# The slots of a gated delta rule: values by channel, a second matrix buffer, and another place for the solution steps

## The chip, the cores and the metric

The kernel runs on one core of one Trainium2 chip. The metric is the device time of one execution in microseconds (us), as the median of several runs.

## The reference

Five layers run one after the other on an input of 32 sequences of 256 tokens with 128 features. This case touches only the first, a gated delta rule with 16 heads of 64:

```python
qkvz = x @ W_in
q, k, v, z = jnp.split(qkvz, 4, axis=-1)
...
qkv = conv_general_dilated(qkv, conv_w, padding=[(3, 0)], feature_group_count=3 * KV)   # 4 taps, by channel
qkv = silu(qkv)
...
q = _l2norm(q) * HD ** (-0.5); k = _l2norm(k)
def step(S, inp):
    S = S * exp(gt)
    pred = einsum('bhk,bhkv->bhv', kt, S)
    S = S + einsum('bhk,bhv->bhkv', kt, (vt - pred) * bt)
    o = einsum('bhk,bhkv->bhv', qt, S)
...
y = norm_w * rmsnorm(y) * silu(z)
return y.reshape(...) @ W_o
```

A layer of experts, window attention, full attention and a second mixture of experts follow. They are the same before and after.

## The kernel before, in words

`delta_attention` works on 64 tiles of 128 rows (two sequences of 64 tokens side by side). One tile is one slot of the loop; four slots make a pair of sequences, so every fourth slot starts without carried state (`goes_on(t)` is false there). The loop body has eight slots written out. There is no planner: each engine has its own program, in an order written out by hand, and semaphores tie them together.

What one slot does:

- Projection and convolution. Keys and values get the four taps of the convolution as four matmuls into one bank (`taps`, line 942) with weights that were multiplied by the taps beforehand (`delta_weights`). Queries come by channel: `query_chunks` (line 952) projects them with channels on the partitions, GpSimd does the taps (`convolve`, lines 1414 and 1419). The gate z is one matmul for each half (`gate_tap`, line 969).
- Silu is tanh on ScalarE (`tanh_of`, line 1248; `tanh_q`, line 1261) and (tanh + 1) times the value on VectorE (`silu`, line 1521; `silu_q`, line 1532). The factor of two is carried along and taken out in the norms and in `W_o`.
- Next products. The keys are normalized (`scale_k`), turned (`turn_heads`, line 979), and multiplied with keys and queries (`products`, line 1010); VectorE multiplies by the decays (`product`, line 1577), GpSimd sets the unit diagonal (line 1455), ScalarE casts the key part to bf16 into `mTb` (line 1297).
- Inverse. Levels 0 to 5 build the inverse of the unit triangular matrix, from blocks of 1 to blocks of 32. In each level TensorE multiplies `mTb` by T (`join_a`, line 1049), VectorE masks the result (line 1650), TensorE multiplies it by TT (`join_t`, line 1061), ScalarE copies the new columns (line 1332); `join_tt` (line 1068) turns them.
- Solution of the slot before. Steps x, r1, r2, r3, r4 and o (`solve`, lines 1087 and 1097) apply the finished inverse with two rounds of refinement. Before the change r1 to r4 and o stand one to each level, 1 to 5.
- State (`state`, line 1128; `from_state`, line 1142), the gate (line 1441), the norm and `project_out` (line 991).

The matmul banks are three rings: `proj` of two, `actb` of four (emptied by ScalarE) and `dveb` of two (emptied by VectorE). `act_slot` and `dve_slot` list the uses of a slot in order. A fill waits until the use that held the same bank is done, and the engines take the uses strictly in that order. This, with the order of each engine's program, sets what can start when. In the levels TensorE's program has taps of the values, whole or by halves, between the joins.

## Time and profile before

| | us |
|---|---|
| median of three runs | 5881.12 (5871.13 to 5889.07) |
| the profiled execution | 5861.0 |
| its span in the profile | 5858.9 |
| loop of the delta rule in it | 181.5 to 3356.4 |

Busy time is the time in which an engine has an instruction running, as a share of the span. In a timeline a line is a group of instructions: start, length, engine, source line, operation, and in brackets the idle time before it with what ended it. An fp32 matmul has two records. A matmul's recorded end includes its way through the array, so I take the pitch from the start of one group to the start of the next.

### The profile page before, as it was taken

What the parts mean: (1) busy time and instruction counts of PE and PEld (TensorE: products, weight loads), DVE (VectorE), ACT (ScalarE), POOL (GpSimd) and SP (SyncE); (2) the same over time, 40 slices, a digit from 0 to 9 for tenths busy, and PEclk for the clock granted to TensorE, in tenths of its full rate; (3) what the DMA queues carried; (4) which work ended last, traced back from release to release, by engine and by line L of the source; (5) the groups of instructions that cost most, each with busy time, mean ns of one, the idle gap of its engine ahead of it and who ended that gap; (6) DMA issues with size and microseconds to landing.
All of it is one profiled execution on the core that took longest, in us unless ns stands there. A gap on an engine that the chain in (4) does not pass through costs nothing. (4 is left out here: it accounts for less than half of the span.)

```text
span 5858.9 us, 206322 instructions
## 1 busy us (share of the span) xinstructions
PE 5108.7 (87%) x78381; PEld 3843.9 (66%) x78382; DVE 3575.9 (61%) x6997; ACT 2857.9 (49%) x5746; POOL 2685.7 (46%) x3045
## 2 busy tenths in 40 slices
PE   4999999999999999999999966779997899996596
PEld 3666666666666666667666644656665666665596
DVE  6666666666666666666666655454445666666444
ACT  1555555555555555555555511523333445452275
POOL 5666666666666666666666532410001000004653
PEclk9999999999999999999999967989999999996598
DMA  3000000000000000000000012200000000001124
GB/s 115 21 25 24 25 25 24 25 25 26 25 25 26 25 26 25 25 26 23 25 24 25 21 37 51 67 26 0 0 0 2 1 0 0 0 0 52 46 70 131
DMA packets 126316, 167.38 MB, mean 29 GB/s; under 512 B 33016, under 2 KB 110880, under 8 KB 123052
## 3 DMA queue, kind: packets, MB, share of 16 engines
q1 hardware_dynamic: 94924, 123.07, 6.8%
q0 software_dynamic: 14080, 26.64, 1.4%
q10 hardware_dynamic: 16640, 8.39, 0.7%
q8 instruction: 460, 7.54, 0.5%
q14 instruction: 212, 1.74, 0.1%
HBM read 118.84 MB, written 105.69 MB: 38 GB/s over the span
## 5 line engine op out<-in xcount | busy, mean ns | idle before, releaser
L942 PE MATMUL bank<-wc,shifted 128*128 128x512 f32 (+1 forms) x2344 | 1071.1, 578 | 11.5 <-issue 8.1
L942 PEld LDWEIGHTS bank<-wc,shifted 128*128 128x128 f32 x2344 | 410.1, 197 | 298.0 <-issue 285.2
L1332 ACT ACTIVATE TT<-bank 128x512 bf16<-128x512 f32 x640 | 367.7, 594 | 361.2 <-PE bank L1068 248.0
L1419 POOL TENSOR_TENSOR qa<-qa,qt 128x512 f32<-128x512 f32 x390 | 487.6, 1272 | 34.8 <-POOL qt L1414 34.8
L1097 PE MATMUL bank<-X,kqe 64*64 64x64 f32 x12480 | 447.1, 221 | 41.6 <-DVE rb L1604 19.5
L1414 POOL TENSOR_TENSOR qt<-qp,cq 128x256 f32<-128x256 f32 x780 | 459.2, 620 | 23.2 <-POOL qa L1419 23.2
L1097 PEld LDWEIGHTS bank<-X,kqe 64*64 64x64 f32 x12480 | 399.7, 135 | 87.9 <-issue 78.1
L1650 DVE TENSOR_TENSOR yb<-bank,masks 128x512 bf16<-128x512 f32 x512 | 352.0, 687 | 163.9 <-PE bank L1049 163.9
L1332 ACT ACTIVATE T<-bank 128x512 bf16<-128x512 f32 x512 | 287.1, 595 | 252.2 <-PE bank L1061 250.3
L3306 DVE TENSOR_REDUCE mxp_full<-bank_full 128x2 f32<-128x512 f32 x524 | 325.7, 686 | 110.2 <-PE bank_full L3055 110.2
L1806 POOL IOTA ids_l1m<- 128x128 int32 x1 | 0.2, 244 | 756.7 <-ACTq L146 756.7
L1049 PEld LDWEIGHTS bank<-T,mTb 128*128 128x128 bf16 x5120 | 202.5, 97 | 211.5 <-ACT T L1332 81.1
L1441 POOL TENSOR_TENSOR z<-z,o_rows 128x1024 f32<-128x1024 f32 x66 | 155.8, 2361 | 390.9 <-DVE z L1521 390.9
L1455 POOL TENSOR_SCALAR_AFFINE_SELECT kqe<-kqe 128x512 f32<-128x512 f32 x260 | 171.5, 660 | 326.6 <-DVE kqe L1577 297.4
L3224 ACT ACTIVATE pr_full<-bank_full 128x512 f32<-128x512 f32 x516 | 266.4, 603 | 95.7 <-PE bank_full L3084 95.7
L2817 POOL MEMSET ob<- 128x128 f32 x1 | 0.2, 205 | 656.2 <-POOLq L2930 656.2
L1049 PE MATMUL bank<-T,mTb 128*128 128x64 bf16 x5120 | 258.9, 194 | 48.0 <-ACT T L1332 48.0
L1604 DVE TENSOR_TENSOR rb<-v,bank 128x512 bf16<-128x512 f32 x260 | 178.3, 686 | 116.6 <-PE bank L1097 116.6
L1248 ACT ACTIVATE th<-bank 128x512 f32<-128x512 f32 x391 | 232.6, 595 | 25.5 <-PE bank L942 13.0
L3303 DVE TENSOR_REDUCE mxp_win<-bank_win 128x4 f32<-128x508 f32 x264 | 163.0, 682 | 109.9 <-PE bank_win L3046 109.9
L1414 POOL TENSOR_TENSOR qa<-qp,cq 128x256 f32<-128x256 f32 x260 | 153.5, 621 | 162.5 <-DVE TT L1592 158.7
L1592 DVE TENSOR_TENSOR TT<-mTb,mask 64x1024 bf16<-64x1024 bf16 x130 | 101.4, 780 | 204.3 <-ACT mTb L1297 202.3
(546 smaller groups left out, 12791.0 us busy)
## 6 DMA issues: line engine op xcount, KB each, us to landing
sent_l0f<-blank_l0f SPq DMA_DIRECT2D x64, 528.0 KB
sent_l1m<-blank_l1m SPq DMA_DIRECT2D x64, 528.0 KB
xin<-sent_l1m SPq DMA_DIRECT2D x139, 66.0 KB
taken_l1m<-back_l1m SPq DMA_DIRECT2D x16, 512.0 KB, 8.6
xin<-sent_l0f SPq DMA_DIRECT2D x75, 66.0 KB, 1.8
x_sb<-in_L_attn_x_dram SPq DMA_DIRECT2D x32, 128.0 KB, 2.8
cw_stage<-in_L_attn_conv_w_dram SPq DMA_DIRECT2D x4, 1024.0 KB, 6.3
x_rows<-x_sb ACTq DMA_DIRECT2D x8, 512.0 KB, 11.8
```

The costliest lines, as they stand in the source:

```text
L942: mm = pe.matmul(bk[:, cols], src[:, j, :], w["wc"][:, j, at * 512 + cols.start:at * 512 + cols.stop], start=(j == 0), stop=(j == TAPS - 1 ...
L1049: mm = pe.matmul(bk[:, i * HALF:(i + 1) * HALF], mTb[:, hh, :], left(T[:, hh, :], l), start=True, stop=True)
L1097: mm = pe.matmul(bk[of(s), i * D0:(i + 1) * D0], a[of(s), hh, :], X[of(s), hh, :], start=True, stop=True)
L1248: nc.scalar.activation(th[:, n % 2, :], proj.banks[n % 2][:, :], ACT.Tanh, scale=1.0 if ch[0] == "v" else 0.5).then_inc(th_ready.sem, 1)
L1332: nc.scalar.activation(dst, bk[:, :].rearrange("p (h a u) -> p h a u", h=8, u=1 << l), ACT.Copy).then_inc(actb.done.sem, 1)
L1414: ins = pool.tensor_tensor((qt if n else qa)[:, H, of(s)], qp[:, H, at:at + BS], tap, ALU.mult)
L1419: ins = pool.tensor_tensor(qa[:, H, :], qa[:, H, :], qt[:, H, :], ALU.add)
L1455: pool.affine_select(out=v, in_=v, compare_op=ALU.not_equal, fill=1.0, base=-s * BS, pattern=[[0, HALF_H], [-1, BS]], channel_multiplier=1 ...
L1604: ins = dve.tensor_tensor(rb[:, hs, :], v2[:, hs, :], bk, ALU.subtract)
L1650: dve.tensor_tensor(group(yb, G), bk[:, :].rearrange("p (a n) -> p a n", n=HALF), c["masks"][:, l, :].unsqueeze(1).to_broadcast([P, 8, HAL ...
L3224: nc.scalar.activation(pr[0:KEYS, u % 2, i, :], bk[0:KEYS, :], ACT.Exp, scale=SCALE).then_inc(st.done.sem, 1)
L3306: dve.tensor_reduce(mxp[:, 2 * first:2 * first + 2, at], bk[:, :].rearrange("p (s k) -> p s k", s=2), AX, ALU.max).then_inc(sc.done.sem, 1)
```

## The change

It rebuilds the slot:

- Values come by channel, as the queries do: `value_chunks` projects them, ScalarE copies the bank to `vp` and writes the last tap, scaled, to `va` (`value_rows`), VectorE adds the other three taps, one channel block at a time (`value_taps`, 24 instructions a slot), and TensorE turns the result into the rows' bank (`turn_v`). The matmul taps of the values are gone, and so is the second half of `wc`.
- Silu is now one ScalarE instruction (`ACT.Silu`) for k, v, z and q; VectorE's part and the tile `th` are gone, and the constants lose their factor of two.
- The turned keys and queries `kqT` and the bf16 matrix `mTb` have two buffers. The convolution of the queries writes straight into `kqT`, and the two copies from `qa` are gone.
- The solution is packed: r1 and r2 in level 1, r3 in level 2, r4 and o in level 3. State comes in level 4, between its `join_a` and its `join_t`. The decays (Exp) come in level 4, the turning of the keys before the last joins of level 5.
- The k0 taps come after the first `from_state`; the products follow; the second `from_state`, the k1 taps, the query squares come behind these.
- On GpSimd the key norm's rsqrt stands inside the convolution, and the unit diagonals around the decayed keys.

```diff
 def act_slot(t):
     names = ["x.0", "x.1"]
     for l in range(1, LEVELS - 1):
-        names += [f"t.{l}.0", f"t.{l}.1"] + ["h"] * (l == 4) + [f"tt.{l}.0", f"tt.{l}.1"]
-    return names + [f"tt.{LEVELS - 1}.0", f"tt.{LEVELS - 1}.1"] + ACT_D
+        names += [f"t.{l}.0", f"t.{l}.1"] + VP_AT.get(l, []) + (EX + ["h"]) * (l == 4) + [f"tt.{l}.0", f"tt.{l}.1"]
+    return names + KT + [f"tt.{LEVELS - 1}.0", f"tt.{LEVELS - 1}.1"] + ACT_D
 def dve_slot(t):
     names = ["a.0.0", "a.0.1"]
...
+        for G in range(2):
+            names += [f"a.{l}.{G}"] + ([f"{STEPS_AT[l]}.{G}"] if l in STEPS_AT else [])
+        if l == 1:
+            names += ["r2.0", "r2.1"]
+        if l == 3:
+            names += ["o.0", "o.1"]
+        if l == 4:
+            names += ["s.0", "s.1"] * state
+    return names + ["ks.0", "ks.1"] * state + ["kq.0", "kq.1"] + ["qs.0", "qs.1"] * state + DVE_D
...
-        kqT = sb("kqT", [P, PAIRS, 2, P])
+        kqT = [sb(f"kqT{t}", [P, PAIRS, 2, P]) for t in range(TPB)]
-        mTb = sb("mTb", [P, H0, P], BF16)
+        mTb = [sb(f"mTb{t}", [P, H0, P], BF16) for t in range(TPB)]
...
             with pe.Fori(0, turns) as b:
                 for t in range(U):
-                    taps(b, shifted[t % 2], "v0", 2, 2)
+                    gate_tap(b, "z0")
                     level_zero(b, t, 0)
                     level_zero(b, t, 1)
                     solve(b, t, "x", 0)
                     solve(b, t, "x", 1)
-                    taps(b, shifted[t % 2], "v1", 0, 2)
+                    gate_tap(b, "z1")
                     for l in range(1, LEVELS):
                         for G in range(2):
                             join_a(b, t, l, G)
                             if l > 1:
                                 join_tt(b, t, l - 1, G)
+                            if l in STEPS_AT:
+                                solve(b, t, STEPS_AT[l], G)
+                        if l == 4 and goes_on(t):
+                            state(b, t)
                         if l == LEVELS - 1:
-                            actb.was_done(pe, b, t, "h")
-                            taps(b, shifted[t % 2], "k0", 0, 4)
-                            if goes_on(t):
-                                state(b, t)
+                            turn_k(b, t)
                         for G in range(2):
                             if l < LEVELS - 1:
                                 join_t(b, t, l, G)
                             else:
                                 join_last(b, t, G)
                         if l <= 2:
-                            taps(b, shifted[t % 2], "v1", l + 1, 1, 1)
+                            turn_v(b, t, l - 1)
+                        if l in VP_AT:
+                            value_chunks(b, 2 * l - 4)
+                            value_chunks(b, 2 * l - 3)
+                        for step in {1: ["r2"], 3: ["o"]}.get(l, []):
+                            solve(b, t, step, 0)
+                            solve(b, t, step, 1)
                         if l == 4:
+                            decay(b, t, 0)
+                            decay(b, t, 1)
                             turn_h(b, t + 2, "h")
-                    query_squares(b, t + 1)
-                    decay(b, t, 0)
-                    decay(b, t, 1)
                     if goes_on(t):
                         from_state(b, t, 0, "ks")
-                        taps(b, shifted[t % 2], "k1", 0, 2)
-                        from_state(b, t, 1, "qs")
+                    actb.was_done(pe, b, t, "h")
+                    taps(b, shifted[t % 2], "k0", 0, 4)
                     decayed(b, t)
...
+                products(b, t, 0)
                 query_chunks(b, 0)
                 query_chunks(b, 1)
+                if goes_on(t):
+                    from_state(b, t, 1, "qs")
+                taps(b, src, "k1", 0, 2)
+                products(b, t, 1)
                 turn_y(b, t)
+                taps(b, src, "k1", 2, 2)
                 query_chunks(b, 2)
                 query_chunks(b, 3)
+                query_squares(b, t + 1)
                 project_out(b, t)
...
+            def silu(b, ch, dst):
+                bk = proj.empty(act, b, ch)
+                half = int(ch[1]) * 8
+                nc.scalar.activation(dst[:, half:half + 8, :].rearrange("p h d -> p (h d)"), bk[:, :], ACT.Silu
+                                     ).then_inc(proj.done.sem, 1)
+            def value_rows(b, i):
+                bk = actb.empty(act, b, f"vp.{i}")
+                own = bk[:, :].rearrange("p (a n) -> p a n", a=2)[:, :, 0:NB * (LEAD + BS)]
+                nc.scalar.activation(vp[:, 2 * i:2 * i + 2, :], own, ACT.Copy)
+                for two in range(2):
+                    ch = 2 * i + two
+                    ins = nc.scalar.activation(by_seq(va[:, ch, :]),
+                                               own[:, two, :].rearrange("p (s n) -> p s n", s=NB)[:, :, LEAD:],
+                                               ACT.Copy, scale=w["cv"][:, ch, LEAD:TAPS])
+                ins.then_inc(actb.done.sem, 1)
...
             with act.Fori(0, turns) as b:
                 for t in range(U):
                     right_side(b, t)
                     squares_k(b, t)
+                    silu(b, "z0", z2)
+                    silu(b, "z1", z2)
                     for l in range(1, LEVELS):
                         if l < LEVELS - 1:
                             for G in range(2):
                                 columns(b, f"t.{l}.{G}", group(T, G), l, left)
+                        if l == 3:
+                            dveb.was_done(act, b, t, "r3.1")
+                            silu(b, "v0", v2)
+                            silu(b, "v1", v2)
+                        if l in VP_AT:
+                            value_rows(b, 2 * l - 4)
+                            value_rows(b, 2 * l - 3)
                         if l == 4:
+                            squares_o(b, t)
+                            decays(b, t)
                             h_to_sbuf(b, t + 2, "h")
+                        if l == 5:
+                            silu_q(b, t + 1)
+                            keys_turned(b, t)
                         for G in range(2):
                             columns(b, f"tt.{l}.{G}", group(TT[t % 2], G), l, right)
...
+            def value_taps(b, f, half, j):
+                for ch in range(4 * half, 4 * half + 4):
+                    n = V_TAPS * f + 4 * (TAPS - 1) * half + 4 * j + ch % 4
+                    if j:
+                        dve.wait_ge(va_taps.sem, va_taps.at(b, n - 3))
+                    own = by_seq(va[:, ch, :])
+                    tap = vp[:, ch, :].rearrange("p (s n) -> p s n", s=NB)[:, :, j:j + BS]
+                    dve.scalar_tensor_tensor(own, tap, w["cv"][:, ch, j:j + 1], own, ALU.mult, ALU.add
+                                             ).then_inc(va_taps.sem, 1)
...
+                        if l == 3:
+                            actb.was_done(dve, b, t, VP[1])
+                            value_taps(b, t + 1, 0, 0)
+                            correct(b, t, "o", 0)
+                            correct(b, t, "o", 1)
+                            value_taps(b, t + 1, 0, 1)
+                        if l == 4:
...
+                            value_taps(b, t + 1, 0, 2)
+                            sum_squares_o(b, t)
...
+                    actb.was_done(dve, b, t, VP[3])
+                    value_taps(b, t + 1, 1, 0)
+                    value_taps(b, t + 1, 1, 1)
+                    actb.was_full(dve, b, t, f"tt.{LEVELS - 2}.1")
+                    odd_columns()
                     decayed(b, t)
```

## Rows read from the trace of the kernel before

**Rows 1.** The page's busy time of each engine over the whole span.

```profile
PE 5108.7 (87%) x78381; PEld 3843.9 (66%) x78382; DVE 3575.9 (61%) x6997; ACT 2857.9 (49%) x5746; POOL 2685.7 (46%) x3045
```

**Rows 2.** Windows, one slot each: start:end, length, busy PE, PEld, DVE, ACT, POOL, granted clock.

```profile
1019.94:1070.87 50.93, 48.72 (x846) 35.41 (x845) 34.38 (x51) 28.43 (x51) 33.50 (x36) 0.97 0.08 24
1070.87:1120.62 49.75, 47.18 (x847) 34.74 (x846) 34.21 (x52) 28.42 (x51) 30.83 (x35) 1.00 0.08 25
1170.35:1216.86 46.51, 43.46 (x654) 31.85 (x653) 29.11 (x44) 28.32 (x51) 30.78 (x35) 1.00 0.08 26
```

**Rows 3.** TensorE's timeline, two slots: start, length, engine, line, operation, count.

```profile
1053.16 3.35 PE L942 MATMUL bank<-wc,shifted 128*128 128x512 f32 x4
...
1061.62 1.18 PE L952 MATMUL bank<-hT,wq 128*128 128x134 f32 x8
1062.64 1.04 PE L979 MATMUL bank<-ident,z 128*128 128x128 f32 x8
1063.60 1.10 PE L1010 MATMUL bank<-kqT 64*64 64x128 f32 x32
...
1069.15 1.88 PE L942 MATMUL bank<-wc,shifted 128*128 128x512 f32 x4
1070.87 0.64 PE L1037 MATMUL bank<-identb,mTb 128*128 128x64 bf16 x16
...
1073.94 1.15 PE L1097 MATMUL bank<-X,kqe 64*64 64x64 f32 x32
...
1077.92 0.68 PE L942 MATMUL bank<-wc,shifted 128*128 128x256 f32 x2
1078.44 0.40 PE L1049 MATMUL bank<-T,mTb 128*128 128x64 bf16 x8
...
1084.34 1.15 PE L1097 MATMUL bank<-X,kqe 64*64 64x64 f32 x32 [0.30 <-DVE rb L1604]
```

**Rows 4.** VectorE's timeline in the same slot.

```profile
1075.14 0.69 DVE L1604 TENSOR_TENSOR rb<-v,bank 128x512 bf16<-128x512 f32 x1 [0.40 <-PE bank L1097]
...
1086.34 1.29 DVE L1521 SCALAR_TENSOR_TENSOR v<-th,bank 128x512 f32<-128x512 f32 x2
```

**Rows 5.** Groups of VectorE: a small operation of its kind, busy, mean ns.

```profile
L2165 DVE SCALAR_TENSOR_TENSOR x_sb<-bank,x_sb 128x128 f32 x64 | 14.2, 284 | 43.7 <-PE bank L2049 43.7
```

**Rows 6.** Groups of ScalarE by line and form: count, busy us, mean ns.

```profile
L1253 ACT ACTIVATE qp<-bank 128x268 f32<-128x268 f32 x264 | 96.9, 392 | 97.1 <-PE bank L952 91.5
...
L1290 ACT ACTIVATE ex<-bank 128x512 f32<-128x512 f32 x130 | 69.9, 593 | 0.0
...
L2707 ACT ACTIVATE xT5t<-bank5t,lnw 128x128 f32<-128x128 f32 x139 | 66.1, 475 | 35.3 <-PE bank5t L2671 35.3
...
L1235 ACT ACTIVATE hT<-bank 128x128 f32<-128x128 f32 x66 | 17.4, 264 | 0.0
```

**Rows 7.** The same view's table loads, all that the trace has.

```profile
L482 ACT ACT_TABLE_LOAD x1 | 1.3, 1283 | 36.4 <-PEq L90 36.4
L498 ACT ACT_TABLE_LOAD x1 | 1.3, 1283 | 0.0
L505 ACT ACT_TABLE_LOAD x1 | 1.3, 1283 | 0.0
```

**Rows 8.** ScalarE's timeline in the first of the slots.

```profile
1093.47 0.64 ACT L1237 ACTIVATE shifted<-hT 128x512 f32<-128x512 f32 x1
...
1102.39 1.06 ACT L1282 ACTIVATE sqT<-o_rows 128x1024 f32<-128x1024 f32 x1 [1.33 <-PE bank L962]
...
1103.84 1.07 ACT L1290 ACTIVATE ex<-bank 128x512 f32<-128x512 f32 x2
```

**Rows 9.** Windows: one microsecond while the clock is low, and 900 us of the loop.

```profile
1053.00:1054.00 1.00, 1.00 (x11) 0.54 (x6) 1.00 (x2) 0.98 (x3) 1.00 (x1) 0.50 0.08 16
1100.00:2000.00 900.00, 852.03 (x14419) 624.11 (x14414) 598.33 (x894) 516.59 (x928) 577.76 (x644) 0.98 0.07 25
```

**Rows 10.** GpSimd's timeline in the prologue.

```profile
158.41 3.32 POOL L1428 TENSOR_TENSOR rs<-rs,halves 128x16 f32<-128x16 f32 x1 [0.18 <-POOL rs L1427]
```

More of the change, by code:

```diff
@@ L681, in __init__, with first @@
         self.all = ahead + [n for s in slots for n in s] + behind
+    def first(self, name):
+        return self.all[:self.ahead].index(name) + 1
     def at(self, t, name):
@@ L747, in carried @@
         return t // STEPS * (STEPS - 1) + t % STEPS
+    QP = [f"qp.{i}" for i in range(PAIRS // 2)]
+    VP = [f"vp.{i}" for i in range(PAIRS // 2)]
+    VP_AT = {2: VP[0:2], 3: VP[2:4]}
+    TAIL = ["y.0", "y.1"]
+    EX = ["ex.0", "ex.1"]
+    KT = ["k.0", "k.1"]
+    ACT_D = QP[0:2] + TAIL + QP[2:]
+    DVE_D = ["kq.2", "kq.3", "sq", "out"]
+    KK = ["k0", "k1"]
+    V_TAPS = PAIRS * (TAPS - 1)
+    STEPS_AT = {1: "r1", 2: "r3", 3: "r4"}
     def act_slot(t):
@@ L1150, in _ @@
                 query_chunks(0, i)
+            for i in range(PAIRS // 2):
+                value_chunks(0, i)
             for ch in KK:
@@ new lines, in past_output @@
+            def past_output(b, t):
+                E = bass.ds(b * U + t, 1)
+                dve.wait_ge(oz_ready.sem, oz_ready.at(b, tail(t)))
+                dve.wait_ge(sq_o.sem, sq_o.at(b, tail(t)))
+                for half in range(2):
+                    hs = slice(half, None, 2)
+                    bk = dveb.empty(dve, b, f"qs.{half}")
+                    dve.tensor_tensor(o[:, hs, :], bk[:, :].rearrange("p (a n) -> p a n", n=D0),
+                                      gate("eg", E)[:, hs, :], ALU.mult).then_inc(dveb.done.sem, 1)
@@ L1627, in _ @@
             dve.wait_ge(zeroed, 2)
-            for ch in KK:
-                silu(0, ch, k2)
+            dve.wait_ge(actb.done.sem, actb.done.at(0, 1 + len(QP) + len(VP)))
+            for half in range(2):
+                for j in range(TAPS - 1):
+                    value_taps(0, 0, half, j)
             sum_squares_k(0, 0)
-            silu_q(0, 0)
-            squares_by_token(0, 0)
             scale_k(0, -1)
```

388 lines of the change are left out of this document (158 added, 230 removed).

## The prediction

> **What bounds the kernel now.** I read the page first: TensorE is busy 5108.7 of 5858.9 us [rows 1]. Then the table of windows, cut at the slots of the delta loop [rows 2]. The loop has 64 slots and takes over half of the span, and the change touches that loop, its prologue and its tail. A slot without carried state takes 46.51 us, one with state 49.75 us, and one of these with a dip of TensorE's clock 50.93 us. TensorE is busy 47.18 of 49.75 us there; VectorE 34.21, ScalarE 28.42, GpSimd 30.83. So TensorE is the bound, and the reader is to see that the other three have about 15 to 21 us of room in a slot.
>
> Next the timeline of TensorE inside a slot [rows 3]. Much of the slot isn't array work but a chain that goes round three engines at each level of the triangular inverse: matmuls into a bank, VectorE masks them, TensorE joins them, ScalarE copies them, next level. In the kernel before, the value taps stand as fillers in the gaps of that chain: half-width taps of 0.52 us after a join. What waits are left are short: 0.30 us for VectorE is a typical one. VectorE takes up a bank 0.05 us after its last matmul (the r1 product is recorded from 1073.94 us to 1075.09, and `rb` starts at 1075.14) [rows 3, 4]. If I add the pitches of all of TensorE's groups in the slot of 49.75 us, in the manner of rows 3, it has 44.9 us of work and 4.85 us of waits, counted from start to start (the profile's idle, 2.57 us, is less, since it counts the end of a matmul as busy).
>
> **What TensorE loses.** Two whole taps of 512 columns take 1.72 us, from 1069.15 to 1070.87 [rows 3]. The values have six whole taps (5.16 us) and four half ones of 0.52 us (2.08 us): 7.2 us in a slot, which go. In their place: four value chunks, at the price of the query chunks, 1.02 us for two (1061.62 to 1062.64), so 2.04 us; and eight transposes, 0.96 us (1062.64 to 1063.60). Net 4.3 us a slot less, 64 x 4.3 = 275 us if nothing else became late. All else on TensorE is moved, not changed.
>
> **What the other engines gain.** VectorE drops eight SCALAR_TENSOR_TENSORs of 512 columns (two take 1.29 us [rows 4], so 5.1 us) and gets 24 of 128 columns. The nearest row is 284 ns busy and 222 ns of own time (14.2 us over 64) [rows 5]: 5.3 to 6.8 us. I take 0.25 us each, 6.0 us; VectorE is even in sum, but twelve of the 24 stand before something that TensorE waits for. ScalarE does Silu in place of Tanh, one for one, and drops two copies of query rows (1.1 us). It gets four value chunks: a copy like the query rows' (392 ns) and two scaled copies of 128 columns, between 264 ns (no pointer) and 475 ns (scale and bias by pointer) [rows 6]; I take 0.36 each and 0.9 us a chunk with the overlap, 3.6 us a slot.
>
> **The table.** In the whole trace before there are three ACT_TABLE_LOADs, 1283 ns each, all ahead of the loop [rows 7]; Tanh and Exp alternate in the loop with none. After the change Silu alternates with Exp. If these two don't share a table, each slot has two loads, one ahead of the decays' Exp and one ahead of the queries' Silu. Two Exps take 1.07 us where one takes 0.593 [rows 6, 8], so a load also breaks an overlap of 0.1: 1.4 us each, 2.8 us of ScalarE a slot. The bounds are zero (a shared table) and 1.4; I take 1.4, because the load at the switch between Exp and Ln [rows 7] shows that functions do part.
> The Trainium skill, ScalarE: Activation LUTs, section "Table sets: the hidden batching unit", puts exp and tanh in one set and tells to do all of one set before switching, which speaks against Silu, Exp, Silu in each slot. Its section "What ACT_TABLE_LOAD costs" gives 2.66 us a switch, with a drain behind the load; an estimate by that would add 1.26 us to each slot over mine, some 81 us. The row shows 1.28 for the load itself.
>
> **A state slot laid out anew.** I walk the new order with these prices, start of the z0 tap = 0. z0, level zero, x and z1 end at 2.75. Levels 1 to 3 now have r1 and r2, r3, r4 and the output step. Each is in VectorE's ring of two banks, so TensorE waits for one VectorE operation again and again: 0.65 before r1.1, 0.45 before the second join, 0.7 before level 2 (r2.0 must leave its bank), 0.45 before r3.1, 0.8 in level 3. These waits come to 3.1 us. Level 2 starts at 8.7, level 3 at 14.3, level 4 at 20.2.
> Level 4: the state matmuls need both masked banks of the level, and VectorE has the output step (ends at 21.0) and four value taps (to 22.0) in front of these: state starts at 23.3, after 1.7 us of waiting, and 0.4 more ahead of it. The joins of level 4 come behind state; ScalarE has both copies by 25.9. Then ScalarE, in this order: squares of the output 1.0, table load 1.4, Exp 0.6, Exp 0.5, three copies for h 0.95 [rows 8]. TensorE's ring of four banks for ScalarE makes the second turn of level 4 wait for the first Exp: ready at 28.9 where TensorE is there at 26.6, a wait of 2.35 us. The turned keys wait for the second Exp and for h (0.75), the last joins 0.3. from_state starts at 31.7.
> Then 1.1 of from_state, k0 taps 3.5: the next products at 36.3 to 37.3. VectorE has by then, behind from_state, the X and v updates (2.4), eight value taps (2.0) and the odd columns (0.6), so it takes the products at 37.9 to 39.2. The second from_state waits 0.95 for their banks. From there TensorE has its own work: 1.1, two taps, products, y, two taps, chunks, query squares, output, 11.2 us. The slot ends at 50.5: 40.7 of work and 9.8 of waits. What I cost at nothing: GpSimd's order (its 30.83 us fit in the slot, the query convolution is done 8 us or more before Silu wants it, and the chain product, unit diagonal, bf16 ends 3 us before level zero, behind eight microseconds of TensorE's own work); if that cover went, level zero would be late by the difference, one for one. SyncE loads the decay rows behind the first query chunk now, not behind the second decay, and they are wanted in level 4, some 20 us later.
> So the cut of 4.3 us is given back: waits grow by 5.0. A state slot gets 50.5 against 49.75, +0.75; without state (no state matmuls, no X and v updates) I get 46.0 against 46.5. Sum: 48 x 0.75 - 16 x 0.5 = +28 us.
>
> **The clock.** In the slot of 50.93 us TensorE's granted clock is at 0.50 for three microseconds, and four records of 512 columns take 3.35 us [rows 3, 9]; 1.2 GHz in place of 2.4. It falls behind a stretch of small matmuls (16 and 64 columns). The mean of 900 us in the loop is 0.98 [rows 9], so 4% of the time is at half clock, 2 us a slot: a dip of some three microseconds in every second slot, about 30 of 64. The new order has a longer thin stretch, levels 4 and 5, 20.2 to 31.7, with half of it waiting. I expect a fall in nearly each slot. A fall costs 1.2 us where TensorE is the bound (50.93 - 49.75) and near 0.4 where ScalarE is; I take 0.8: 64 x 0.8 - 30 x 1.2 = +15 us. Bounds: -36 (none) to +41 (1.2 in each).
>
> **Prologue.** The first rsqrt, 3.32 us [rows 10], moves ahead of the first convolution, which now waits for the key sums: +5 us, bounds 0 and +10. The smaller weight stage is hidden by the gates. Tail: nothing.
>
> Forecast: 28 + 15 + 5 = +48 us. The profiled execution took 5861.0 us, its span 5858.9; the median of the three runs is 5881.1, 20 us more. So 5909 by the profiled one and **5929 on the scale of the median**; I give 5930.
>
> **Rivals.**
> *The waits are covered (the full gain).* TensorE stays the bound, waits stay at 4.85 us: -275 + 5, near 5611. For it: no other engine is busy over 36 us in a slot. Against it: the in-order rings above, and fillers gone from the levels. Somewhere on that way, each microsecond that my 9.8 is too high gives 64 us; from 1.1 us on the result is faster. All on this side but the table: 0.20.
> *Silu shares Exp's table.* The load of 1.4 us in front of the first Exp goes, and all behind it is earlier: 64 x 1.4 = 90 us less, 5842. Faster. For it: only the fact that Tanh and Exp do. 0.08. It isn't added to the first.
> *ScalarE and the clock together cost more.* Each fall reaches the k0 taps at half clock: 3.35 us where two take 1.72, so 1.6 for two and 3.2 for four, less the 0.8 I took, less 0.5 to 0.9 that VectorE's own lateness (37.9) hides. A load that first lets the engine run empty would sit in the same place, ahead of the first Exp. Together up to +1.5 us a slot over the forecast, 6030. 0.22.
> *No difference* within 0.3% of 5881 (about what a measurement of this kernel can tell from no change): my gains and losses, each of 5 us a slot, cancel better than I say. 0.17.
> The forecast itself, 5900 to 5970: 0.33.
>
> **Numbers.** Faster by over 0.3%: 0.28. Within: 0.17. Slower: 0.33 + 0.22 = 0.55. The range, 5790 to 6040, leaves out most of the full gain (0.13) and the end of the third rival (0.07).
>
> **What would show it.** Slots of 51 us in the loop; two table loads a slot; a wait of TensorE's turn (join_tt) of over 2 us for ScalarE in level 4/5 and one of 1.7 us for VectorE ahead of the state matmuls; TensorE busy near 43 us of a slot; the clock's mean in the loop below 0.98. The forecast is wrong if state slots are at 48 us or less, if waits in levels 4 and 5 are under 3 us together, or if there are no loads.

## The result, and the profile after

The changed kernel takes 6188.5 us (6185.3 to 6192.1, four runs) where the kernel before takes 5876.1 (5865.1 to 5889.1): a ratio of 1.0529, 95% interval 1.0508 to 1.0550. It is 312 us slower; I had forecast 50 slower.

First the page's engine line of after, in the place of [rows 1]. TensorE's busy time fell by 142 us, those of VectorE and ScalarE rose by 423 and 307.

```profile
span 6185.9 us, 208859 instructions
PE 4966.8 (80%) x78517; PEld 3921.8 (63%) x78518; DVE 3999.2 (65%) x8037; ACT 3165.0 (51%) x6527; POOL 2752.7 (45%) x3035
```

The table of windows, in the place of [rows 2]: a state slot, one without state, two state slots, and the 900 us of [rows 9]. The granted clock is the last column but two.

```profile
1004.16:1061.52 57.36, 46.35 (x848) 37.13 (x847) 40.16 (x67) 33.06 (x63) 35.18 (x37) 0.91 0.07 23
1061.52:1112.04 50.52, 42.29 (x657) 32.84 (x656) 37.10 (x60) 33.09 (x63) 32.89 (x35) 0.93 0.08 24
1112.04:1169.04 57.00, 45.24 (x849) 35.97 (x848) 42.52 (x67) 32.98 (x63) 32.27 (x35) 0.91 0.07 22
1169.04:1224.52 55.48, 46.41 (x848) 37.27 (x847) 39.27 (x67) 33.06 (x63) 32.34 (x35) 0.91 0.07 22
1100.00:2000.00 900.00, 740.41 (x13115) 589.53 (x13106) 651.51 (x1070) 542.54 (x1031) 546.21 (x586) 0.92 0.07 23
```

All of it is in the loop. The first matmul of level zero comes at 185.4 us and the last slot's at 3644.8, so 63 slots take 54.9 us each; before it is 181.5 and 3307.1, 49.6 each. 63 times 5.3 is 334, and the spans differ by 327.

TensorE's timeline of the slot at 1112.04, in the place of [rows 3], shortened:

```profile
1111.17 1.02 PE L984 MATMUL bank<-wz,x_sb 128*128 128x512 f32 x2
...
1119.88 0.41 PE L1068 MATMUL bank<-T,mTb 128*128 128x64 bf16 x8 [0.55 <-DVE X L1641]
...
1125.53 0.40 PE L1068 MATMUL bank<-T,mTb 128*128 128x64 bf16 x8
...
1131.93 0.41 PE L1068 MATMUL bank<-T,mTb 128*128 128x64 bf16 x8 [0.47 <-DVE o_rows L1645]
...
1138.96 1.99 PE L1146 MATMUL bank<-X,kd 64*64 64x64 f32 x64 [5.80 <-DVE yb L1685]
1140.89 1.04 PE L1080 MATMUL bank<-yb,TT 128*128 128x64 bf16 x16
1141.73 1.04 PE L1012 MATMUL bank<-rows_m,rows_w 118*128 118x512 bf16 x2
...
1145.53 0.41 PE L1087 MATMUL bank<-identb,T 128*128 128x64 bf16 x8 [1.26 <-ACT ex L1308]
...
1148.26 1.16 PE L1158 MATMUL bank<-S,kqT 64*64 64x64 f32 x64
...
1152.98 1.10 PE L1026 MATMUL bank<-kqT 64*64 64x128 f32 x32
```

From the z0 tap at 1111.17, levels 2, 3 and 4 start at 8.7, 14.4 and 20.8 us; the forecast had 8.7, 14.3 and 20.2. Then the state matmuls start at 27.8 where I had 23.3, behind a wait of 5.80. Later in the slot the lateness grows more slowly: `from_state` starts at 37.1 where I had 31.7, the slot ends at 57.0 where I had 50.5. This is the longer of two kinds of state slot. The wait ahead of state is 5.8 us in 16 of the 48 and 3.4 in the other 32, as in the next slot, where state starts 26.0 us behind the z0 tap:

```profile
1194.15 1.98 PE L1146 MATMUL bank<-X,kd 64*64 64x64 f32 x64 [3.40 <-DVE yb L1685]
```

VectorE's timeline of the slot at 1112.04 shows what the state matmuls wait for, and GpSimd's lies beside it:

```profile
1128.36 2.91 DVE L1554 SCALAR_TENSOR_TENSOR va<-vp,cv,va 128x128 f32<-128x128 f32 x4
1131.19 1.27 DVE L1645 COPY o_rows<-bank 128x512 f32<-128x512 f32 x2
1132.39 5.23 DVE L1554 SCALAR_TENSOR_TENSOR va<-vp,cv,va 128x128 f32<-128x128 f32 x4
1137.54 1.28 DVE L1685 TENSOR_TENSOR yb<-bank,masks 128x512 bf16<-128x512 f32 x2
...
1142.20 1.13 DVE L1554 SCALAR_TENSOR_TENSOR va<-vp,cv,va 128x128 f32<-128x128 f32 x4
...
1152.17 2.18 DVE L1554 SCALAR_TENSOR_TENSOR va<-vp,cv,va 128x128 f32<-128x128 f32 x8
```

```profile
1132.50 2.62 POOL L1447 TENSOR_TENSOR kqT<-kqT,qt 128x512 f32<-128x512 f32 x2 [0.18 <-POOL qt L1442]
1135.09 2.38 POOL L1471 TENSOR_TENSOR z<-z,o_rows 128x1024 f32<-128x1024 f32 x1
1145.01 0.27 POOL L1475 TENSOR_SCALAR fs<-ss 128x16 f32<-128x16 f32 x1 [7.54 <-DVE ss L1575]
```

Four taps take 1.13 us while GpSimd is idle and 5.23 while it is busy, which is as long as three of GpSimd's instructions, two sums of L1447 (2.62) and the product (2.38), and a short tap. The groups and the waits of the whole execution say the same:

```profile
L1554 DVE SCALAR_TENSOR_TENSOR va<-vp,cv,va 128x128 f32<-128x128 f32 x1560 | 771.6, 558 | 0.8 <-ACT va L1272 0.7
L1308 ACT ACT_TABLE_LOAD x65 | 83.4, 1283 | 1.1
L1281 ACT ACT_TABLE_LOAD x65 | 83.4, 1283 | 1.2
PE bank L1146 <- DVE yb L1685: 201.5, 48, 5.8
PE bank L1087 <- ACT ex L1308: 90.5, 64, 2.2
PE bank L1080 <- DVE yb L1685: 67.9, 80, 3.4
```

### The profile page after: what moved, and what is told of

It is laid out like the page before. It is cut to its first block and busy times, and to the rows that moved or that the text cites. A ratio compares the mean times of both kernels' runs of the same rounds, so it can differ in the third digit from the quotient of the medians.

```text
span 6185.9 us, 208859 instructions
## 1 busy us (share of the span) xinstructions
PE 4966.8 (80%) x78517; PEld 3921.8 (63%) x78518; DVE 3999.2 (65%) x8037; ACT 3165.0 (51%) x6527; POOL 2752.7 (45%) x3035
## 5 line engine op out<-in xcount | busy, mean ns | idle before, releaser
L1554 DVE SCALAR_TENSOR_TENSOR va<-vp,cv,va 128x128 f32<-128x128 f32 x1560 | 771.6, 558 | 0.8 <-ACT va L1272 0.7
L1442 POOL TENSOR_TENSOR qt<-qp,cq 128x256 f32<-128x256 f32 x780 | 530.2, 709 | 11.8 <-POOL kqT L1447 11.8
L1447 POOL TENSOR_TENSOR kqT<-kqT,qt 128x512 f32<-128x512 f32 x390 | 504.3, 1313 | 34.8 <-POOL qt L1442 34.8
L944 PE MATMUL bank<-wc,shifted 128*128 128x512 f32 x1056 | 514.1, 621 | 2.6 <-ACT shifted L1250 2.6
L1485 POOL TENSOR_SCALAR_AFFINE_SELECT kqe<-kqe 128x512 f32<-128x512 f32 x260 | 194.7, 749 | 681.7 <-DVE kqe L1596 652.6
L1116 PEld LDWEIGHTS bank<-X,kqe 64*64 64x64 f32 x12480 | 395.3, 135 | 90.5 <-issue 70.8
L1068 PE MATMUL bank<-T,mTb 128*128 128x64 bf16 x5120 | 281.0, 201 | 110.3 <-DVE o_rows L1643 36.9
L1068 PEld LDWEIGHTS bank<-T,mTb 128*128 128x128 bf16 x5120 | 225.4, 103 | 200.5 <-DVE o_rows L1643 43.7
L944 PEld LDWEIGHTS bank<-wc,shifted 128*128 128x128 f32 x1056 | 193.9, 199 | 178.1 <-issue 167.6
L1087 PE MATMUL bank<-identb,T 128*128 128x64 bf16 x4096 | 219.0, 199 | 90.5 <-ACT ex L1308 90.5
L1080 PE MATMUL bank<-yb,TT 128*128 128x64 bf16 x4096 | 213.6, 206 | 74.2 <-DVE yb L1685 67.9
L1261 ACT ACTIVATE qp<-bank 128x268 f32<-128x268 f32 x264 | 104.1, 394 | 298.6 <-PE bank L954 290.5
L1596 DVE TENSOR_TENSOR kqe<-bank,ex 128x512 f32<-128x512 f32 x260 | 166.4, 681 | 136.1 <-PE bank L1026 136.1
```

Of the source, the lines that this page charges most:

```text
L944: mm = pe.matmul(bk[:, :], src[:, j, :], w["wc"][:, j, at * 512:(at + 1) * 512], start=(j == 0), stop=(j == TAPS - 1))
L1068: mm = pe.matmul(bk[:, i * HALF:(i + 1) * HALF], mTb[t % 2][:, hh, :], left(T[:, hh, :], l), start=True, stop=True)
L1080: mm = pe.matmul(bk[:, i * HALF:(i + 1) * HALF], TT[t % 2][:, hh, :], yb[:, hh, :], start=True, stop=True)
L1087: mm = pe.matmul(bk[:, i * HALF:(i + 1) * HALF], T[:, G * 8 + i, :], right(c["identb"][:, :], l), start=True, stop=True)
L1116: mm = pe.matmul(bk[of(s), i * D0:(i + 1) * D0], a[of(s), hh, :], X[of(s), hh, :], start=True, stop=True)
L1442: ins = pool.tensor_tensor((qt if n else qa)[:, H, of(s)], qp[:, H, at:at + BS], tap, ALU.mult)
```

## Experiments: what the taps wait for

The theory after this reading: a tap that meets GpSimd at work is held until GpSimd's instruction ends ("held": its record is longer by that time). The rivals: twenty-four taps are too many for VectorE anywhere; or the two table loads a slot make the loss.

**one_input** takes the second tile out of the tap, so that only `vp` is read.

```diff
-                    dve.scalar_tensor_tensor(own, tap, w["cv"][:, ch, j:j + 1], own, ALU.mult, ALU.add
+                    dve.tensor_scalar(own, tap, w["cv"][:, ch, j:j + 1], None, ALU.mult).then_inc(va_taps.sem, 1)
```

> The kernel after, with each of the 24 value taps of a slot as vp x tap (one tile input) in place of va + vp x tap (two tile inputs); the sums over taps are left out, so the values differ. Same count, place, size and signals. Theory A (two inputs from SBUF make a VectorE instruction wait for GpSimd's, which reads SBUF too): the four taps ahead of the level 4 masks fall from 5.2 us to 1.1, TensorE's wait before the state matmuls from 5.8 us to under 2, the slot by about 4 us of 55.1, and the time to 5920 to 5960 us. Theory B (a tap is dear in itself: short instructions, a pointer, a semaphore each): the taps keep their mean of 558 ns and the time stays at 6150 us or more.

It took 6135.8 us; the ratio to the kernel before is 1.0434 (1.0401 to 1.0467), here and below with its 95% interval. That is 53 less than after, and in neither of the two ranges. The taps still average 493 ns, and TensorE waits 192.5 us in all for yb ahead of state, against 201.5. The idea that a tap waits only because it takes two tiles fell; a tap with one is held as well.

**taps_later** leaves the taps as they are and moves only the four that stand ahead of level 4's masks, to behind the additions to S.

```diff
                             correct(b, t, "o", 1)
-                            value_taps(b, t + 1, 0, 1)
...
+                            value_taps(b, t + 1, 0, 1)
                             value_taps(b, t + 1, 0, 2)
```

> The kernel after with one call moved on VectorE: the four taps that stood ahead of the level 4 masks now come behind the state additions, all work kept. Theory A: there GpSimd is past its convolution for most of the time, so they take little over 1.1 us, TensorE waits under 2.5 us for the state matmuls, and the time is 5930 to 5990. Theory B: the 5.2 us are paid again ahead of the last masks and of the sum of squares, and at most 1.5 us of a slot come back, 6090 or more.

6026.4 us, 1.0236 (1.0203 to 1.0269): 162 less, between the ranges of theory A and theory B. The wait ahead of state is 31.1 us in all, 0.7 at most. Half of the loss was these four taps and their place.

**lock_probe** times forms of VectorE's instruction by themselves.

> A program of its own, not the kernel: it copies x to the output and computes nothing of the reference. VectorE goes through nine forms of instruction on the 2x64 windows of a 128x128 tile, six of each, three times over: with GpSimd idle, with GpSimd in a row of 128x1024 additions that read SBUF, and with GpSimd in a row of 128x1024 fills that read nothing. Forms: multiply-add of two SBUF tiles with a pointer scalar (stt_ptr, the form of the taps) and with a constant (stt_imm); scaling of one SBUF tile with a pointer (ts_ptr) and with a constant (ts_imm), and the same over 63 columns of each window (ts_odd); an addition of two SBUF tiles (tt_sbuf); scaling of a PSUM tile (ts_psum); multiply-add of a PSUM tile and an SBUF tile (stt_psum); a sum over an SBUF tile (reduce). Theory A (an instruction that reads two SBUF tiles is held for the whole of GpSimd's one): stt_ptr, stt_imm and tt_sbuf rise from about 0.35 us to 1 to 2.4 us beside the additions, the rest don't. Theory B (the pointer is the second read): stt_ptr, ts_ptr and ts_psum rise, stt_imm no more than they. Theory C (an even SBUF to SBUF scaling runs in a mode that takes both ports): ts_ptr and ts_imm rise too, ts_odd, ts_psum, stt_psum and reduce stay, and ts_ptr and ts_imm rise beside the fills as well, where the forms with two tiles don't.

Groups by form, busy us and mean ns:

```profile
L84 POOL TENSOR_TENSOR gc<-ga,gb 128x1024 f32<-128x1024 f32 x72 | 166.2, 2345 | 11.4 <-DVE idle_reduce L69 11.4
L53 DVE SCALAR_TENSOR_TENSOR reads_stt_ptr<-tap,weight,acc 128x128 f32<-128x128 f32 x6 | 14.2, 2429 | 0.2 <-POOLq L81 0.2
L59 DVE TENSOR_SCALAR reads_ts_imm<-tap 128x128 f32<-128x128 f32 x6 | 13.9, 2374 | 0.0
L53 DVE SCALAR_TENSOR_TENSOR idle_stt_ptr<-tap,weight,acc 128x128 f32<-128x128 f32 x6 | 1.7, 347 | 8.2 <-POOL gc L76 8.2
L67 DVE SCALAR_TENSOR_TENSOR reads_stt_psum<-bank,weight,acc 128x128 f32<-128x128 f32 x6 | 1.6, 334 | 0.0
L57 DVE TENSOR_SCALAR writes_ts_ptr<-tap,weight 128x128 f32<-128x128 f32 x6 | 62.6, 20758 | 0.0
```

Beside GpSimd's additions of 2345 ns a tap takes 2429 ns against 347, and so does every multiply, multiply-add and addition that takes its tiles from SBUF alone, with a pointer or without. The same multiply-add with one tile in PSUM takes 334. The pointer isn't the cause. Beside the fills one scaling was held for 61.8 us, until the last fill, so the forms behind it met none. One multiply-add, the first of its six at 171.18, was held for 16.05 us, until seven additions in a row were through: the delay can be several of GpSimd's instructions.

**lock_forms** gives each form and each kind of GpSimd's work a row of its own:

> A second program of its own (it copies x to the output). For each of eight forms VectorE runs four instructions on 128 columns, first with GpSimd idle, then from the start of a row of twelve 128x1024 additions of GpSimd, then from the start of a row of twelve fills of that size; in lock_probe the fills were through before half of the forms had begun. Forms: multiply-add of two SBUF tiles with a pointer and with a constant, scaling of one SBUF tile of 128 columns (even) and of 127 (odd), each with a pointer and with a constant, scaling of a PSUM tile with a pointer, a sum over an SBUF tile. Theory C (an even scaling from SBUF to SBUF runs in a mode that takes both ports; an odd one reads one): stt_ptr and stt_imm rise to 2.4 us beside the additions and not beside the fills, ts_even and ts_ptr_even rise beside both, the odd forms, the PSUM form and the sum beside neither. Theory D (each scaling or multiply-add with an SBUF tile is held, the length doesn't matter): ts_odd and ts_ptr_odd rise to 2.4 us beside the additions too. Theory B (the pointer counts as a read): ts_ptr_odd rises, ts_odd doesn't.

```profile
L51 DVE SCALAR_TENSOR_TENSOR reads_stt_ptr<-tap,weight,acc 128x128 f32<-128x128 f32 x4 | 9.5, 2433 | 0.2 <-POOLq L82 0.2
L59 DVE TENSOR_SCALAR reads_ts_odd<-tap 128x127 f32<-128x127 f32 x4 | 9.3, 2380 | 18.5 <-POOLq L82 18.5
L59 DVE TENSOR_SCALAR fills_ts_odd<-tap 128x127 f32<-128x127 f32 x4 | 2.1, 983 | 9.1 <-POOLq L82 9.1
L51 DVE SCALAR_TENSOR_TENSOR fills_stt_ptr<-tap,weight,acc 128x128 f32<-128x128 f32 x4 | 1.1, 348 | 26.9 <-POOLq L82 26.9
L63 DVE TENSOR_SCALAR reads_ts_psum<-bank,weight 128x128 f32<-128x128 f32 x4 | 1.1, 345 | 18.5 <-POOLq L82 18.5
L65 DVE TENSOR_REDUCE reads_reduce<-tap 128x1 f32<-128x128 f32 x4 | 0.9, 279 | 26.6 <-POOLq L82 26.6
```

Theory D holds beside the additions: each scaling with an SBUF tile is held, 128 or 127 columns, and theories B and C as I put them fall. A scaling is held by fills too (983 ns, the length of a fill, against 223), a multiply-add isn't (348). A PSUM tile, or a sum, passes. It fits that one_input gave so little: it put a form that is held by reads and fills in the place of one that is held by reads.

The Trainium skill, SBUF — State Buffer, section "Who interferes with whom", says that a VectorE instruction with two SBUF inputs contends with a GpSimd instruction that reads SBUF and not with one that only writes, that a tensor_scalar can contend by its 2-port mode, and that a tensor_reduce doesn't. The rows agree (2433 and 348; 2380 and 983; 279). It is a rule that I had not weighed. In the slot shown, the four taps ahead of level 4 met three of GpSimd's instructions, 5.0 us together, and took 5.23.

**after_pool_short** and **before_pool_short** leave out most of GpSimd's work and keep the taps where they are.

```diff
-                            ins = pool.tensor_tensor((qt if n else qa)[:, H, of(s)], qp[:, H, at:at + BS], tap, ALU.mult)
+                            if n:
+                                ins = pool.tensor_tensor(qt[:, 4 * half:4 * half + 1, s * BS:s * BS + 1],
+                                                         qp[:, 4 * half:4 * half + 1, at:at + 1],
+                                                         w["cq"][:, 4 * half:4 * half + 1, j:j + 1], ALU.mult)
...
```

> The changed kernel with GpSimd's query convolution cut to its first tap: of the other three taps and their sums one column each is computed, so that the queries are wrong and nine 2.5 to 3.3 us stretches of GpSimd go from each slot; VectorE's and TensorE's instructions are the same. Theory (the taps wait for GpSimd's instructions): L1554 falls from a mean of 558 ns to under 330 with hardly one over 0.6 us, TensorE's wait for yb ahead of the state matmuls from 5.8 us to under 1.5, and the time from 6188 by at least the 162 us of taps_later, to 5930 to 6030 us. Rival (twelve taps and the four ahead of level 4 are too much for VectorE in themselves): 6130 to 6190 us.

> The same cut in the kernel before. Theory (before, little of VectorE's work on the path met a busy GpSimd): 5840 to 5880 us, so that the cut is worth at least 130 us more to the changed kernel than to this one. Rival (GpSimd holds VectorE in both alike): 5650 to 5750 us, the same gain as in the changed kernel.

The changed kernel came to 6109.9 us, 1.0399 (1.0367 to 1.0431), 79 less and not the 160 to 260 that I expected; the kernel before to 5858.6, 0.9984 (0.9963 to 1.0005). So the three taps of GpSimd's convolution cost the changed kernel 1.3% and the kernel before nothing that can be told from zero. The reason can be read in before's trace: the instructions of two tiles that VectorE does there beside the convolution take one of them from a bank in PSUM (`yb`, `rb`, `X`; [rows 4] has `rb` and `v`), the form that the probe shows as not held. But my number missed, and the timelines of VectorE and GpSimd in after_pool_short show why:

```profile
1156.98 3.22 DVE L1560 SCALAR_TENSOR_TENSOR va<-vp,cv,va 128x128 f32<-128x128 f32 x4
```

```profile
1157.14 2.39 POOL L1477 TENSOR_TENSOR z<-z,o_rows 128x1024 f32<-128x1024 f32 x1 [8.47 <-DVE o_rows L1649]
```

VectorE's own output step releases GpSimd's product of z and o, just as the four taps begin. With most of the convolution's work gone that one instruction still holds them, 3.22 us for four, and the wait ahead of state is 3.8 us in every state slot: 181.8 us in all in place of 201.5. The place of the taps makes the meeting, not only how busy GpSimd is.

**taps_in_gaps** puts none in levels 3 and 4, eight behind the right side, sixteen behind the products.

```diff
-                            actb.was_done(dve, b, t, VP[1])
-                            value_taps(b, t + 1, 0, 0)
...
-                    value_taps(b, t + 1, 1, 0)
-                    value_taps(b, t + 1, 1, 1)
+                    value_taps(b, t + 1, 0, 0)
+                    value_taps(b, t + 1, 0, 1)
...
-                    value_taps(b, t + 1, 1, 2)
+                    value_taps(b, t + 1, 0, 2)
+                    for j in range(TAPS - 1):
+                        value_taps(b, t + 1, 1, j)
```

> The changed kernel with its taps put where the traces show VectorE with time to spare and GpSimd idle or in short work: none in levels 3 and 4, eight behind the right side (where eight stood), sixteen behind the products (where four stood). Theory (the loss beside the table loads is the taps that wait for GpSimd's instructions ahead of work that TensorE needs): TensorE's waits for yb ahead of the state matmuls, for o_rows ahead of level 4 and for last in level 6 go, 3 to 4 us a slot against the 2.5 of taps_later, and the time comes to 5930 to 6000 us. Rival (twenty-four taps fill VectorE wherever they stand): sixteen in a row make TT of the next slot late, and the time stays at the 6026 us of taps_later or above.

5902.8 us, 1.0057 (1.0036 to 1.0077): under the range that I gave, 286 less than after (4.7 points of the ratio). Twenty-four taps aren't too many: all work is kept, their mean is 378 ns, and the longest takes 781 ns where it took 2459 in after. TensorE's wait for ex has grown from 90.5 to 141.7 us (I take it that TensorE now comes to it earlier):

```profile
PE bank L1087 <- ACT ex L1308: 141.7, 64, 2.2
PE bank L1146 <- DVE yb L1687: 31.0, 48, 0.6
```

## Experiments: the table loads

**tanh_for_silu** has Tanh for each Silu of the loop; **one_input_tanh** joins it with one_input.

```diff
-                    nc.scalar.activation(v, v, ACT.Silu).then_inc(qs_ready.sem, 1)
+                    nc.scalar.activation(v, v, ACT.Tanh).then_inc(qs_ready.sem, 1)
```

> The kernel after with Tanh in each place of Silu, which leaves the product with the argument out; nothing else changes and no table is loaded in the loop. If the load ahead of the first Exp is on the path (1.28 us and an overlap of 0.1 lost, 64 slots): 80 to 95 us less, 6095 to 6110. If ScalarE's room covers it: within 15 us of 6188.

> Both edits at once: one-input taps and Tanh in place of Silu (both leave work out). If the two costs stand one behind the other on the same chain, the gains add: 5830 to 5870, which is 0 to 50 below the kernel before. If each hides the other, it is no faster than the better of the two alone.

6055.8 us, 1.0288 (1.0257 to 1.0319): 133 less than after, where I had expected 80 to 95, the price of one load on the path. TensorE's wait for ex falls from 90.5 us to 14.5, 76 less. Its busy time falls too, from 4966.8 to 4901.8 us for the same 78517 records, and the mean clock rises from 0.906 to 0.917: with the wait shorter, less of what follows it runs at half clock. The eight records of the k0 taps, for one, take 3.7 us in each of the 64 slots here, and up to 5.1 in 28 slots of after. The two falls, 76 and 65 us, come to 141, so they cover the 133. Both edits together give 5980.0, 1.0164 (1.0133 to 1.0196), 208 less, more than 53 + 133 but far from the 5830 to 5870 that I had put down for them.

**exp_early** keeps Silu, and Exp goes with its matmuls to level 1. A one-column activation ahead of each place draws the load into a gap of ScalarE.

```diff
+                    nc.scalar.activation(table[:, :], blank[:, 0, 0:1], ACT.Exp)
                     for l in range(1, LEVELS):
+                        if l == 2:
+                            nc.scalar.activation(table[:, :], blank[:, 0, 0:1], ACT.Silu)
...
+                        if l == 1:
+                            decays(b, t)
```

> The changed kernel with Exp and the table loads drawn forward as in exp_early_taps_later, and its taps where the change has them. On top of taps_later that was worth 20 us, on top of taps_in_gaps 130. Theory (the loads' price and the taps' are each hidden behind the other: where taps make VectorE late in levels 4 to 6, an earlier Exp has less to give): 6070 to 6150 us here, with the wait of 5.8 us for yb as before. Rival (the price of the loads adds to the rest): 6188 - 133 = 6055 us, that of tanh_for_silu.

> As taps_later, and the decays' Exp goes from level 4 to level 1 (their matmuls too), each of the two table loads drawn forward into a gap of ScalarE by an activation of one column (an Exp behind the Silu of z1, a Silu behind the tt columns of level 1). Theory (what is left of the loss is the table loads in levels 4 and 5, as the 133 us that tanh_for_silu gave back): 6026 - 133 = 5893 us, 5870 to 5925, the wait of TensorE for ex in levels 4 and 5 gone. Rival (the loads are paid wherever they stand, since ScalarE feeds every level): 5960 to 6030, with new waits of TensorE for T and TT of levels 1 and 2 of about 1 us a slot.

Alone it takes 6062.6 us, 1.0321 (1.0299 to 1.0343): 126 less than after, what the rival said and not my theory of a hidden price. ScalarE still makes the two loads a slot, at 1140.58 and 1147.97 in one of its slots, in gaps. On top of taps_later it gave only 20 (6007.0, 1.0222, 1.0190 to 1.0253), which the intervals can't tell from nothing: eight taps stand in level 4 in that run and met GpSimd's product of z, 3.68 us for eight, and TensorE waited 2.74 us for `last` in the place of ex.

**exp_early_taps_in_gaps** has both.

> The same taps, with Exp and both table loads drawn forward as in exp_early_taps_later. There the wait for ex had gone and TensorE waited 2.74 us for last instead, behind eight taps of level 4 that took 3.68 us. Theory (that wait was the taps again): with them away the table loads' price comes off too, 2 us a slot under taps_in_gaps, 5780 to 5880 us, at or under the kernel before. Rival (VectorE's chain of levels 5 and 6 is the bound): 5930 us or more, the wait for last still above 2 us.

5772.7 us (5742 to 5791), 0.9815 (0.9762 to 0.9868): 1.9% faster than the kernel before. Its windows, two state slots and 900 us:

```profile
1049.71:1098.18 48.47, 42.87 (x848) 33.96 (x847) 35.84 (x67) 32.90 (x65) 31.77 (x35) 1.00 0.08 26
1098.18:1147.58 49.40, 42.97 (x849) 34.06 (x849) 37.48 (x68) 33.02 (x65) 34.04 (x37) 1.00 0.08 25
1100.00:2000.00 900.00, 790.71 (x15052) 623.33 (x15051) 666.06 (x1216) 620.01 (x1225) 622.45 (x672) 1.00 0.08 26
```

TensorE is busy 42.9 us of a slot against 47.2 in [rows 2], the cut of 4.3 that the forecast had. The clock is granted in full.

## Experiments: the clock

In after the matmuls behind the wait ran at half clock: the state group takes 1.99 us where it takes 1.16 at 2.4 GHz, L1080 1.04 where it takes 0.64. The window that begins there has a mean clock of 0.60, and the groups in it up to L1068 are 2.4 us longer in all than in slots at full clock. The fall came while TensorE was idle: from 1136.00 to 1138.90, inside the wait of 5.80 us, the granted clock is 0.50 already. The window:

```profile
1138.96:1145.90 6.94, 5.68 (x115) 4.75 (x115) 4.64 (x9) 4.34 (x7) 0.53 (x3) 0.60 0.22 80
```

**filler** puts ten matmuls into that wait, **filler_short** five, **filler_short_tanh** five in tanh_for_silu.

```diff
+                for i in range(5):
+                    pe.matmul(actb.banks[n % len(actb.banks)][:, :], c["ident"][:, :], w["wz"][:, 0:512], start=True, stop=True)
```

> The changed kernel with ten 128x512 float32 matmuls of TensorE added ahead of the state matmuls of each slot that has them, into the bank that join_t overwrites next: their result is not used. They stand in the wait of 5.8 us for yb and take about 5 us of it at full clock. Theory (the fall of the clock in that wait costs: behind it the matmuls of levels 4 and 5 ran at half clock, 2.4 us longer in all): the state matmuls take 1.16 us instead of 1.99, the mean clock rises from 0.906 to 0.92 or more, and the time falls by 40 to 110 us to 6080 to 6150. Rival (what is late there is VectorE and ScalarE, so the clock is no cost of its own): 6170 to 6200 us.

> As filler, with five matmuls in place of ten. The ten took 8.83 us, 0.88 each, and ran 3 us past the end of the wait that they should have filled; five take 4.4 us of its 5.8. Theory 1 (the fall of the clock behind the wait costs up to the 2.4 us that the matmuls of levels 4 and 5 are longer): the state matmuls take 1.16 us, and the time falls by 40 to 110 us, to 6080 to 6150. Theory 2 (the gain is eaten by the wait for ex, which rose from 1.26 to 2.21 us a slot beside filler, since ScalarE's chain of squares, table load and Exp ends no sooner): the clock rises as well, and the time falls by at most 70 us, to 6120 to 6188. Theory 3 (no cost of the clock): 6185 to 6200.

> The same five matmuls in tanh_for_silu, where Tanh stands for every Silu so that no table is loaded in the loop (the output is another for it). Theory 1: it gains as much as filler_short does over the changed kernel. Theory 2 (there the wait for ex is short, so that what the clock gives back isn't eaten by it): it gains 40 to 110 us on the 6056 of tanh_for_silu, at least 30 more than filler_short gains. Theory 3: 6050 to 6065.

Ten took 8.83 us in place of about 5, and ran past the wait: 6357.9, 1.0836 (1.0793 to 1.0878). Nothing on the time follows from that run. Five gave 6153.3, 1.0480 (1.0460 to 1.0500), 35 less than after. Rows of filler_short:

```profile
1180.80 4.54 PE L1143 MATMUL bank<-wz,ident 128*128 128x512 f32 x10
1185.27 1.16 PE L1152 MATMUL bank<-X,kd 64*64 64x64 f32 x64
PE bank L1087 <- ACT ex L1315: 126.5, 64, 2.2
```

State is at full clock, the mean clock 0.933 instead of 0.906, and the wait for ex grew by 36 us: it takes back a part of what the matmuls gained. The filler has a price of its own, too. Five take 4.5 us from start to start, and the wait is only 3.4 in 32 of the 48 state slots. In these, such as the one shown, state starts about 1 us after VectorE's masks were ready (here at 1184.23), which is up to 34 us in all. So the half clock in the state slots costs some 35 us of the 312, and, as an estimate from these numbers, up to 70. With Tanh the gain is 19 (6037.1, 1.0276, 1.0248 to 1.0304, beside 1.0257 to 1.0319 without the filler), less than a comparison here tells, and not the 40 to 110 of theory 2. The slots without state got no filler, so what their dip costs isn't measured.

## Why the prediction was wrong

**What held.** The cut on TensorE (42.9 us of a slot where the clock is at full, in exp_early_taps_in_gaps; 45 to 46 in after, where it isn't), the walk through levels 1 to 3 (8.7, 14.4, 20.8 us), two loads of 1283 ns a slot, and the sign. The first Exp starts 0.02 us after its load, so my 1.4 stands; of the 2.66 us that the Trainium skill, ScalarE: Activation LUTs, section "What ACT_TABLE_LOAD costs", gives for a switch with its drain, the trace shows the load's 1.28 and no second half. value_rows takes 0.8 us a chunk (from 1125.27 to 1126.06), 0.9 forecast.

**The step that failed:** "I take 0.25 us each, 6.0 us", and with it "four value taps (to 22.0) in front of these: state starts at 23.3". The price came from a row of another stage whose instruction takes one of its two tiles from a bank [rows 5], the form that the probes show as never held, and GpSimd was asked only whether its 30.83 us fit in the slot. The taps take 558 ns each, 12 us a slot and not 6. The four ahead of state take 5.23 us in one state slot of three, and 2.83 in the 3.4 us kind read above, and not 1.0. With the 0.6 us that level 4 starts late, that is most of why state starts at 27.8 or 26.0 us and not at 23.3. Placing them where VectorE and GpSimd have time took off 286 us of 312; my sum had 64 x 1 us in all for the four on the path. The trace of before did have a row for it, in the gates' stage ahead of the loop, where GpSimd works beside VectorE: one input tile, 128 columns, minimum 333 ns, median 455, maximum 4416 (GpSimd has a fill of 4.28 us at 68.55 there).

```profile
L526 DVE TENSOR_SCALAR gate_h<-x_sb,mr x64: 333/455/4416, 36.4 to 92.5; 128x128 f32 x56, 128x128 f32<-128x128 f32 x8
```

**The table load** was right in its length and its place, and too small in what it costs. The wait for Exp that it was to make, 2.35 us, measured 1.26 in the slot shown and 2.2 at most, behind a state that came late. I priced the shared table at 90 us; without loads, or with the loads in gaps, the kernel is 126 to 133 faster. The wait for Exp alone gave back 76; most of the rest is TensorE's matmuls behind that wait, 65 us slower in all at the lower clock. I had priced the clock by itself and left it out of the table's price. With the taps out of the way, Exp early is worth 130 too (1.0057 to 0.9815).

**The clock.** My 15 was a difference: 51 us (64 x 0.8) in the changed kernel less 36 in the one before. The fillers give 35 and up to 70 for the state slots of the changed one, so the 51 was of the right size; the difference to the kernel before wasn't measured.

**The slot without state** came to 50.5 and not 46.0. It has no state matmuls, but the same taps ahead of the same masks, and the wait for yb stands before the joins (3.43), with 1.30 for ex behind it:

```profile
1086.75 1.20 PE L1080 MATMUL bank<-yb,TT 128*128 128x64 bf16 x16 [3.43 <-DVE yb L1685]
1091.50 0.41 PE L1087 MATMUL bank<-identb,T 128*128 128x64 bf16 x8 [1.30 <-ACT ex L1308]
```

**The rivals.** The third, ScalarE and the clock together at 6030, had a mechanism that the runs show, the half clock behind the wait for Exp; but it was the smaller part, and its engines weren't those of the large one, VectorE and GpSimd. The full gain of 275 isn't there even with both causes gone: 1.9%, some 110, came through, though TensorE's busy time in exp_early_taps_in_gaps, 4830.6 us, is 278 less than before. The rest came back as waits, 6 us a slot (42.9 busy of 48.5 to 49.4). The largest of them on VectorE, for rb, kqe, X and yb, are 53.0, 52.7, 35.2 and 31.0 us, where before had 19.5 for rb and under 8 for each of the others in these places; the forecast of 5 us more a slot had waits of this kind. That they are the price of the rings of two banks is my reading, which no run tests.

## What to carry to other kernels

Before small VectorE instructions go into a slot, lay GpSimd's timeline beside their new place: a scaling, addition or multiply-add that takes all its tiles from SBUF can cost the rest of whatever GpSimd runs then, 1.3 to 2.4 us here for one of 0.35. Four of them ahead of the masks that feed the array cost half of this loss, and with all twenty-four in other places the kernel is 0.6% slower than before and not 5.3%. A price from another row holds only for the same form: with a tile in PSUM the same instruction isn't held. A new function on ScalarE is priced with its table load, and the load is drawn into a gap by an activation of one column.

## What the runs showed of the hardware

- A scaling of a single SBUF tile is held by GpSimd just as one that adds two: 2380 ns beside reads and 983 beside fills, against 223 alone; 127 columns as well as 128. A multiply-add of two SBUF tiles is held beside reads (2433) and not beside fills (348). With its tile in PSUM it is free (345 against 348), and so is a sum (279).
- Beside a row of fills one scaling of 0.28 us waited 61.8 us, until all were through, and one multiply-add 16.05 us over seven additions; in a shorter row of fills four scalings took 2.09 us. I don't know what decides it.
- Ten full-width float32 matmuls took 8.83 us at the full clock, 0.88 each.
